# Repeated identity products on TensorE in four waits, and an earlier bias row

### What does this kernel compute?

```
xn = layernorm(x)
# attention branch, on layernorm(xn)*g1 + be1
q, k, v = split(a @ qkv_w + qkv_b)              # 16 heads of 8
qf, kf = elu(q) + 1, elu(k) + 1
y = (qf @ (kf^T v)) / max(qf @ sum(kf), 1e-6)
x1 = xn + y @ out_w + out_b
attn = x1 + gelu(layernorm(x1)*g2 + be2 @ w1 + b1) @ w2 + b2
# expert branch, on xn
weights, sel = top_k(xn @ gate_w, 2); weights = softmax(weights)
h = swiglu(xn @ dense_1_w[e] + dense_1_b[e]);  y_e = h @ dense_2_w[e] + dense_2_b[e]
out = x + attn + sum over the two chosen experts of weight * y_e
```

### What does the change do?

Four runs of fp32 products of the identity with itself (128x128) are added to TensorE's stream, written to a bank that nothing reads: 16 ahead of the first key-value product, 10 ahead of batch 0's transposes of the second norm, 7 ahead of the first expert tile, 34 ahead of batch 7's transposes. The product that forms the values' bias row and its copy by ScalarE stand earlier in their streams.

```diff
@@ ScalarE
             gate_exp(0)
             elu_q(0, 0)
+            act.wait_ge(s("bv_done"), 1)
+            a.activation(bv_rows[:, :], banks[:, 6, 0:D], ACT.Copy).then_inc(s("bv_saved"), 1)
             elu_k(0, 0)
             elu_q(0, 1)
             elu_k(0, 1)
-            act.wait_ge(s("bv_done"), 1)
-            a.activation(bv_rows[:, :], banks[:, 6, 0:D], ACT.Copy).then_inc(s("bv_saved"), 1)
             gate_exp(1)
@@ TensorE
+            def stay_warm(place, n):
+
+                for _ in range(n):
+                    mm(place, ident[:, :], ident[:, :], start=True, stop=True)
+
@@ in pe_step
                     project_kv(b + 2, 1, (0,))
+                if b == -1:
+                    pe.wait_ge(s("bv_saved"), 1)
+                    stay_warm(banks[:, 6, 0:D], 10)
+                if b + 1 == NBATCH - 1:
+                    pe.wait_ge(s("gelu_done"), 2 * (b + 1) * NF)
+                    stay_warm(banks[:, 6, 0:D], 34)
                 if att:
                     trans_b(b + 1, 0)
@@ ahead of the first step
             project_q(0, 0)
             project_q(0, 1)
+            pe.wait_ge(s("gates_ready"), NBATCH)
+            mm(banks[:, 6, 0:D], ones_b[:, 0:P], bias_v[:, 0, :], start=True, stop=True).then_inc(s("bv_done"), 1)
             pe.wait_ge(s("slots_ready"), 1)
             project_kv(0, 0)
             project_kv(0, 1)
-            pe.wait_ge(s("gates_ready"), NBATCH)
-            mm(banks[:, 6, 0:D], ones_b[:, 0:P], bias_v[:, 0, :], start=True, stop=True).then_inc(s("bv_done"), 1)
             rank(1, 7)
+            pe.wait_ge(s("bv_saved"), 1)
+            stay_warm(banks[:, 6, 0:D], 16)
             kv_acc(0)
@@ the expert tiles
             for n in range(2):
                 rows_up(n)
+            pe.wait_ge(s("bT_split"), 2 * MID + 1)
+            stay_warm(banks[:, 7, 0:D], 7)
             for n in range(NM + 1):
```

### What does the profiler show before the change?

One profiled execution on the slowest core, in us unless ns is written; L12 is line 12 of the kernel. 1 busy time (PEld: TensorE's weight loads), 2 busy tenths in 40 slices (PEclk: granted clock), 3 DMA queues, 4 the chain that ended last, 5 costly groups with the idle time before them and its releaser, 6 DMA issues.

```text
span 519.3 us, 11741 instructions
## 1 busy us (share of the span) xinstructions
PE 468.4 (90%) x3592; PEld 429.9 (83%) x3592; DVE 397.2 (76%) x987; ACT 333.8 (64%) x761; POOL 344.5 (66%) x333
## 2 busy tenths in 40 slices
PE   3689569899899999999699999999999999999566
PEld 3688569788788888888599999999899999998555
DVE  6989586886959787766777777877677778764994
ACT  2597948695756566566677677777777677773132
POOL 8698777777777777600077787778777786773510
PEclk9999688999999999999899999999999999999969
DMA  7400111111141111204167687877677776834964
GB/s 272 127 3 7 52 53 52 54 59 52 44 135 53 48 55 55 67 2 135 51 181 236 197 246 203 246 203 234 199 232 219 225 225 198 245 94 148 398 256 170
DMA packets 47191, 74.42 MB, mean 143 GB/s; under 512 B 9197, under 2 KB 29561, under 8 KB 47130
## 3 DMA queue, kind: packets, MB, share of 16 engines
q1 hardware_dynamic: 38490, 56.62, 35.9%
q0 software_dynamic: 8640, 17.06, 9.5%
HBM read 51.17 MB, written 23.39 MB: 144 GB/s over the span
## 4 chain that ended last, share of the span: by engine, by line
PE 71%; DVE 15%; ACT 7%; issue 4%; DMA 1%; SPq 1%; POOL 1%; DVEq 0%; ACTq 0%
PE banks L1422 12%; PE banks L1398 10%; PE banks L1408 9%; PE banks L1296 8%; PE banks L1281 6%; PE banks L1410 3%; PE banks L1235 3%; PE banks L1385 3%; PE banks L1226 3%; PE banks L1171 2%; PE banks L1250 2%; DVE stats L698 2%; PE banks L1214 2%; PE banks L1424 1%; ACT ek L549 1%
## 5 line engine op out<-in xcount | busy, mean ns | idle before, releaser
L424 POOL DMA_INDIRECT expert_rows<-xn_rows,slot_u x128 | 128.5, 1004 | 41.1 <-issue 38.4
L455 POOL DMA_INDIRECT expert_out<-bb,xg_first x48 | 54.8, 1143 | 59.1 <-ACT bb L648 42.7
L1422 PE MATMUL banks<-w_ring,hs 128*128 128x128 f32 x568 | 82.9, 282 | 0.5 <-DVE hs L1122 0.5
L1099 DVE TENSOR_TENSOR w_split<-ew_ring,w_split 128x512 fp32r<-128x512 f32 x71 | 49.1, 692 | 38.9 <-ACT w_split L607 37.9
L1422 PEld LDWEIGHTS banks<-w_ring,hs 128*128 128x128 f32 x568 | 75.4, 193 | 1.6 <-DVE hs L1122 0.7
L1408 PE MATMUL banks<-xT_p,w_split 128*128 128x256 f32 x426 | 71.6, 297 | 0.0
L1398 PE MATMUL banks<-xT_p,w_split 128*128 128x256 f32 x426 | 68.7, 297 | 2.6 <-DVE xT_p L1109 2.2
L455 POOL DMA_INDIRECT expert_out<-bb,ek x48 | 57.2, 1192 | 15.9 <-issue 13.1
L455 POOL DMA_INDIRECT expert_out<-bb,x x46 | 52.9, 1150 | 14.3 <-issue 11.2
L637 ACT ACTIVATE ysb<-banks,w_ring 128x256 f32<-128x256 f32 x142 | 60.0, 484 | 3.3 <-PE banks L1398 3.1
L1408 PEld LDWEIGHTS banks<-xT_p,w_split 128*128 128x128 f32 x426 | 61.7, 194 | 0.0
(11 more groups left out here) (218 smaller groups left out, 933.7 us busy)
## 6 DMA issues: line engine op xcount, KB each, us to landing
ew_ring<-in_ew SPq DMA_DIRECT2D x71, 256.0 KB, 3.1
w_ring<-in_ew2g SPq DMA_DIRECT2D x71, 129.0 KB
x_all<-in_src SPq DMA_DIRECT2D x8, 512.0 KB, 4.2
aT_all<-expert_out SPq DMA_DIRECT2D x8, 512.0 KB, 9.8
xn_rows<-expert_out SPq DMA_DIRECT2D x8, 512.0 KB, 11.1
out<-x_all SPq DMA_DIRECT2D x7, 512.0 KB, 3.0
xg_first<-expert_rows SPq DMA_DIRECT2D x24, 132.0 KB
ek<-expert_rows SPq DMA_DIRECT2D x24, 132.0 KB
```

The costliest lines, as they stand in the source:

```text
L424: g.indirect_dma_start(xs, bass.IndirectOffsetOnAxis(ap=index, axis=0), src, None)\
L455: g.indirect_dma_start(ye, bass.IndirectOffsetOnAxis(ap=xg[n % RX][:, t, D:D + 1].bitcast(U32), axis=0), yo[:, n % RY, t, :], None, bounds ...
L1099: v.tensor_tensor(w1_split[:, n % RS, 1, :], ew_ring[:, n % RW, :], w1_split[:, n % RS, 0, :], ALU.subtract).then_inc(s("w1_low"), 1)
L1422: mm(banks[:, 6 + n % 2, t * D:(t + 1) * D], hs[:, n % 2, c * MT + t * P:c * MT + (t + 1) * P], w2_ring[:, u, c * D:(c + 1) * D], start=(c ...
```

### How fast was the old version?

| | |
|---|---|
| median of 3 runs | 520.65 us |
| the profiled execution, its own time | 521.53 us |
| its span in the trace | 519.3 us |
| TensorE busy | 468.4 us (90%) |
| VectorE busy | 397.2 us (76%) |
| ScalarE busy | 333.8 us (64%) |
| GpSimd busy | 344.5 us (66%) |
| mean granted TensorE clock | 0.97 |
| share of the chain that ended last, TensorE | 71% |

### What was expected?

TensorE was taken to bound the kernel nearly throughout (90% busy, 71% of the chain of waits). Gains of 2.5 + 1.5 + 0.7 + 0.5 = 5.2 us gave 515.4 us, expected between 513.4 and 518.4.

### Faster or slower?

New time over old: 0.9927, so faster.

The changed kernel takes 516.72 us (median of 6 runs, 515.07 to 517.51), the kernel before beside it 520.68 us (6 runs, 518.25 to 521.73). The ratio is 0.9927, with a 95% interval of 0.9898 to 0.9957: about 4 us less. The profiled execution took 517.51 us, with a span of 515.5 us. TensorE is busy for 475.7 us, 7.3 us more than before. In the experiments further down, runs more than 1.5% above the fastest run of their kernel are left out of the ratios, as slow ones: that concerns three of the twelve runs in which the changed kernel was timed again.

What follows compares the result with a forecast made beforehand.

Steps and rivals of the forecast that it cites:

- The first wait: 16 products ahead of the first key-value product: of some 4 us only the part until ScalarE is free counts, 2.5 us.
- The bias row: The bias row's copy (0.28 us) only changes its place ahead of ScalarE's rows: gain 0.
- The second wait: Batch 0's second-norm transposes, a key projection and the first up-projection, at half clock, gain until VectorE's features bind: 1.5 us.
- The first expert tile: Tile takes 3.4 instead of 2.0 us; the 2.5 us gap ahead stays unfilled, clock may fall anyway: 0.7 of 1.4 us.
- The last batch: Products gain 2 us, but the last down-projection waits for VectorE's additions: only the earlier transposes count, 0.5 us.
- the 34 products fit the wait and fill it: Last batch: 34 products take 7.9 us at full clock, in a stretch of 9.4 us before their consumers.

### Why was the prediction right, and where it was not?

The kernel became faster, and by about as much as forecast: 516.72 us against 515.4, from 520.68 (ratio 0.9927, 0.9898 to 0.9957). The forecast was a sum of four gains, 2.5 + 1.5 + 0.7 + 0.5 = 5.2 us, one for each run of added products. The main cause is that TensorE's clock stays at 2.4 GHz, or returns to it earlier, in two places: in the first batch and at the first expert tile. In the traces the key-value product behind the first wait takes 2.05 instead of 3.81 us, and the first expert tile 1.90 instead of 3.40. The runs of 16 and 10 products, with a memset of GpSimd moved out of the way, gained 2.45 us (517.68 beside 520.13, ratio 0.9961, 0.9942 to 0.9981); without moving it 1.6 us, with an interval across 1; and the memset moved alone gave nothing measurable (519.87 beside 520.00). The runs of 7 and 34 gained 2.35 us (517.65 beside 520.00, ratio 0.9958, 0.9938 to 0.9979), of which the traces put 1.4 to 1.6 us down to the 7; the 34 alone were not measurably faster (ratio 0.9995, 0.9975 to 1.0016). A sum of four places was the right picture; three of its terms hang on the trace that is taken, and two effects were missing.

- **The first wait, forecast 2.5 us: right.** The 16 products fill 3.74 us of a wait of over 4, and in the profile batch 0's second-norm transposes start 2.85 us earlier. ScalarE's rows, which end near 64 us, cap the gain, as the prediction said: its copy comes 1.89 us earlier, and not the some 4 us by which the two products behind the wait are shorter. Over ten traces the stretch is 2.3 us shorter with the products (17.5 against 19.8 us on average). The Trainium skill ("TensorE: Matmul & The Clock Gate", section "Why this matters for your kernels") gives as a rule that there should be "No PE-idle gaps >~3µs between matmul bursts". Behind the wait of 4.37 us the trace agrees. The rule is too lax for this kernel, though: the clock also fell behind 2.94 us and, in the changed kernel ahead of the first expert tile, behind 2.52 us.
- **The bias row, forecast 0: right.** Moved alone it made no difference (ratio 1.0014, 0.9997 to 1.0032).
- **The second wait, forecast 1.5 us: right in one trace only.** Behind 2.94 us of idle time the clock fell in the trace of before, and the stretch to batch 1's attention took 9.14 us, 1.7 us more than after the change. In four other traces without the 10 products it took 7.33 us, behind nearly the same idle time (2.93 us in one of them), and with them 7.42. On average that is 0.3 us. The prediction took one trace's fall of the clock for a property of the kernel.
- **The first expert tile, forecast 0.7 us: right in the two profiled executions, half its size over more traces.** The clock fell there all the same, as the prediction allowed for, and the 7 products then ran at 1.2 GHz and took 2.96 us. But the clock was back at 2.4 GHz when the tile began, and it took 1.90 us where it had taken 3.40. From the last transposes of the batch steps to the third tile it is 12.32 us before and 11.59 after, 0.7 us less. Yet the trace of before was the shortest of its kind: the four traces with the 7 products average 11.4 us and the six without 13.0, 1.6 us.
- **The last batch, forecast 0.5 us: zero in the changed kernel.** That VectorE's additions bind it was right: the last down-projection waits 1.62 us for them. From the second-norm transposes to the end the trace took 18.70 us before and 18.71 after, at half clock for 4.9 and for 3.4 us. The step that failed is that the 34 products fit the wait and fill it. The wait is as long as VectorE's second norm takes, and the transposes that wait for it started 12.2 us after the added products, not 9.4: 4.47 us were left behind the products, and the clock fell in them. In one trace where only 1.84 us were left, the clock held and the stretch took 18.24 us, the forecast 0.5.
- **Missing: a collision on the way.** GpSimd's memset of 1.40 us holds up VectorE in batch 2's second norm, and GpSimd's stream, paced by its scatters, does not move with TensorE's. A step of 27.4 us took 28.8 in the kernel before, 27.5 after, and 29.9 in a kernel without the 34 products. In that trace the clock had fallen at 64 us, the lead was 1.2 us smaller, and the memset met VectorE's last eight instructions (3.84 instead of 2.14 us). That the changed kernel passes the memset gave its profiled execution 1.3 us that the prediction had not counted, and it can take gain back in other runs: timed once more, the change gained 2.1 us, with single runs from 513.4 to 521.9 us, and the execution profiled there (521.64 us) has the step at 29.96 us. With the memset ten scatters later the changed kernel took 516.02 us, no run over 517.5. The Trainium skill ("SBUF — State Buffer", section "Who interferes with whom") says that a VectorE instruction in a 2-port mode, which `tensor_scalar` can enter, and a GpSimd instruction exclude each other for a whole instruction. The trace agrees, with 2.06 us for a `tensor_scalar` instruction of 0.17 us, which ends with the memset; which mode it was in, no run shows.
- **Missing: a loss in the last batch.** Batch 7's second norm came 6.55 us earlier at its start and only 3.82 us at its end. VectorE waited 1.49 us for a load of the experts' rows, which before it did not. GpSimd's first addition, which waits for such a load, came 2.1 us later relative to TensorE, and its four additions of 2.35 us then stood back to back; small VectorE instructions that met them took 7.0 us longer than alone, before the change 5.8. Together that is the 2.7 us. Over ten traces this stretch takes 19.5 to 22.6 us, and it grows with the time from its start to GpSimd's first addition: 6.3 to 6.6 us in the four traces up to 20.1 us, 7.3 in two of 21.0, and 7.8 to 8.9 in the four from 21.4 on. The five traces with the first products average 21.6 us, the five without 20.2. Why the loads land later was not found, since the first is issued 3.6 us ahead of the stretch in both profiled executions. So some 1.4 us given back here is seen, not explained.

The forecast of 5.2 us was larger than the 4.0 measured at first. In the two profiled executions the four terms come to 2.9, 1.7, 0.7 and 0, that is 5.3; the memset adds 1.3 and the last batch takes 2.7 back, which leaves 4.0. So the nearness of the forecast is in part luck: two effects that it had not counted went opposite ways, and two of its terms fit the one trace that they were read from. Averaged over the ten traces the terms come to 2.3, 0.3, 1.6 and 0, that is 4.2, with some 1.4 returned in the last batch. The median of all eighteen runs of the changed kernel is 517.4 us.

The lines of the loss, GpSimd's first addition in the kernel before and then in the kernel after:

```profile
484.40 2.36 POOL L464 TENSOR_TENSOR aT_all<-aT_all,xn_rows 128x1024 f32<-128x1024 f32 x1 [11.40 <-DMA xn_rows<-expert_out]
```

```profile
479.95 2.36 POOL L464 TENSOR_TENSOR aT_all<-aT_all,xn_rows 128x1024 f32<-128x1024 f32 x1 [13.47 <-DMA xn_rows<-expert_out]
```

### What carries over to other kernels?

Filler products pay where TensorE's work behind a wait is on the path and the wait outlasts them by little; where another engine's chain ends last they gave nothing that the times show (0.5 us in one trace), though the clock was higher. Before sizing them, look at several traces: an idle time of 2.5 to 3 us brought the clock down in some of them only. And a lead of one engine moves it against the streams of the others that keep their own pace, so look for what is issued at a fixed time beside the path, here one memset, and move it where nobody waits.

### What did the hardware show that was not expected?

- The granted clock fell behind an idle time of 2.94 us in one trace and stayed at 2.4 GHz behind 2.93 us in another, with TensorE's work ahead of both alike. Ahead of the first expert tile it fell behind 2.52 us in the changed kernel, and not behind 2.53 us in the same kernel with the later memset.
- It also fell in a stretch that was not idle: in the kernel with runs of 16, 10 and 7 products TensorE's waits between 62 and 65 us are 0.65, 0.79 and 0.77 us, and the clock was at half for 3.4 us from about 64.5 us on. It fell there in the changed kernel's second profiled execution too, and in four other traces with the 16 products it stayed at 2.4 GHz.
- Fillers that run at half clock can still pay: 7 products took 2.96 us (1.73 in the trace where they met the full clock). The first expert tile started 0.8 us later behind the batch steps than before the change, but it ran at full clock and took 1.90 us instead of 3.40.
- One memset of 1.40 us cost its step between 0 and 2.5 us, by which VectorE instruction it met.
